# Two attention layers with heads of eight rows: one product for all heads' queries or keys, the rotation kept in the scores' rows, copies in another order

## The diff under test

In `l1x` the eight rows of all 16 heads stand together in 128 columns of weights (`wq8`, `wk8`), so one product makes all queries and one all keys. ScalarE copies 128 columns of queries instead of 512; VectorE spreads the keys over four blocks, each multiplied by a 0/1 column (`own_rows`) that keeps one head of a group of four. The mask enters the scores by four products of one row (bf16, 512 columns) ahead of the scores, and GpSimd multiplies the mask's rows for them. In `l1f` the 24 empty rows take the rotation's other terms: the weights' columns are filled once with the swapped and the plain halves, queries are multiplied by one table and keys by another, and the scores' own sum adds the terms. So one query product of two is gone, one of two key products, one of two multiplications each, and GpSimd's additions; the front has three jobs instead of four. The tables are written by 32 small loads between the context loads and the bias loads. In both lists copies and regrouping steps change places, and in `l1f` the copy of unit 1 goes from ScalarE to VectorE.

```diff
-    dict(name="l1f", units=4, heads=16, dim=8, front=4),
+    dict(name="l1f", units=4, heads=16, dim=8, front=3),
...
     "l1x": dict(
         PE=[("S", 0, "own"), ("OP", 0, "before"), ("F", 1, "next"), ("V", 0, "last"), ("V", 1, "last"), ("V", 2, "last"),
             ("V", 3, "last"), ("F", 2, "next"), ("T", 0, "own"), ("OB", 0, "last"), ("T", 1, "own"), ("F", 3, "next"),
-            ("F", 0, "after"), ("OT", 0, "last"), ("T", 2, "own"), ("T", 3, "own")],
+            ("F", 0, "after"), ("T", 2, "own"), ("OT", 0, "last"), ("T", 3, "own")],
         ACT=[("F", 0, "next"), ("E", 0, "own"), ("SP", 0, "last"), ("E", 1, "own"), ("F", 1, "next"), ("E", 2, "own"),
-             ("F", 3, "next"), ("E", 3, "own"), ("OT", 0, "last"), ("C", 3, "own")],
+             ("E", 3, "own"), ("F", 3, "next"), ("OT", 0, "last"), ("C", 3, "own")],
...
     "l1f": dict(
         PE=[("S", 0, "own"), ("OP", 0, "before"), ("F", 1, "next"), ("V", 0, "last"), ("V", 1, "last"), ("V", 2, "last"),
-            ("V", 3, "last"), ("F", 2, "next"), ("T", 0, "own"), ("OB", 0, "last"), ("T", 1, "own"), ("F", 3, "next"),
-            ("F", 0, "after"), ("OT", 0, "last"), ("T", 2, "own"), ("T", 3, "own")],
-        ACT=[("F", 0, "next"), ("E", 0, "own"), ("SP", 0, "last"), ("E", 1, "own"), ("E", 2, "own"), ("C", 1, "own"),
-             ("E", 3, "own"), ("OT", 0, "last"), ("C", 2, "own"), ("C", 3, "own")],
+            ("V", 3, "last"), ("F", 2, "next"), ("T", 0, "own"), ("OB", 0, "last"), ("T", 1, "own"),
+            ("F", 0, "after"), ("T", 2, "own"), ("OT", 0, "last"), ("T", 3, "own")],
+        ACT=[("F", 0, "next"), ("E", 0, "own"), ("SP", 0, "last"), ("E", 1, "own"), ("E", 2, "own"), ("E", 3, "own"),
+             ("C", 2, "own"), ("OT", 0, "last"), ("C", 3, "own")],
         DVE=[("M", 0, "own"), ("OP", 0, "before"), ("M", 1, "own"), ("M", 2, "own"), ("M", 3, "own"), ("F", 1, "next"),
-             ("F", 2, "next"), ("C", 0, "own"), ("OB", 0, "last"), ("F", 3, "next")],
-        POOL=[("Y", 0, "after"), ("F", 2, "next"), ("F", 3, "next")]),
+             ("C", 0, "own"), ("OB", 0, "last"), ("F", 2, "next"), ("C", 1, "own")],
+        POOL=[("Y", 0, "after")]),
...
+            for g in range(4):
+                for j in range(4):
+                    rows = slice(32 * g + 8 * j, 32 * g + 8 * j + 8)
+                    for table, at in ((cosq1, 4 + j % 2), (sinq1, 4 + j // 2)):
+                        load(table[rows, :], a["cf"][32 * g:32 * g + 8, P * at:P * at + P], in_turns)
...
+                            pool.tensor_tensor(mask_row[t], tile(MASK, b), ones_bf[:, :], ALU.mult)
...
-            pool.tensor_scalar(sinq1[:, :], sin1, 8 ** -0.5, None, ALU.mult).then_inc(step("l1f.tables"), 1)
+            pool.wait_ge(in_turns, 16 * 32)
+            pool.tensor_scalar(cosq1[:, :], cosq1[:, :], 8 ** -0.5, None, ALU.mult)
...
+            for dst, src, at in ((qa, qb, 8), (qa, qa, 16), (qa, qb, 24), (ka, ka, 8), (ka, kb, 16), (ka, kb, 24)):
+                last = pool.tensor_copy(dst[:, :, at:at + 8], src[:, :, 0:8])
+            last.then_inc(step("l1f.tables"), 1)
+            for dst, n in ((wq8, "q"), (wk8, "k")):
+                last = pool.tensor_copy(dst.rearrange("p (g m d) -> p m g d", g=4, m=4),
+                                        w1x[n].rearrange("p (m g r) -> p m g r", m=4, g=4)[:, :, :, 0:8])
...
-                        act.activation(qT[t][:, 0:BANK], bk[:, :], ACT.Identity, scale=8 ** -0.5, bias=ones_at).then_inc(f_drained[r], 1)
+                        act.activation(qT[t][:, 0:P], bk[:, 0:P], ACT.Copy, scale=8 ** -0.5).then_inc(f_drained[r], 1)
...
-                            last = product(0, w1x["q"], 0, 4, yT[t])
+                            last = product(0, wq8, 0, 1, yT[t])
                         if u == 2:
-                            last = product(0, w1x["k"], 0, 4, cT[t])
+                            last = product(0, wk8, 0, 1, cT[t])
...
-                        if u < 3:
-                            last = product(0, w1f[("qa", "qb")[u - 1]], 0, 4, yT[t])
+                            last = product(0, w1f["qa"], 0, 4, yT[t])
                         else:
                             product(0, w1f["ka"], 0, 1, yT[t])
-                            product(P, w1f["kb"], 0, 1, yT[t])
-                            last = pe_.matmul(bk[:, 2 * P:2 * P + 32], yT[t][:, :], w1f["v"], start=True, stop=True)
+                            last = pe_.matmul(bk[:, P:P + 32], yT[t][:, :], w1f["v"], start=True, stop=True)
...
+                        if n == "l1x":
+
+                            for c, bk in enumerate(banks):
+                                one = slice(32 * c, 32 * c + 1)
+                                pe_.matmul(bk[:, :], ones_bf[one, :], mask_row[slot][one, :].unsqueeze(1).to_broadcast([1, HEADS, P]),
+                                           start=True, stop=False, skip_group_check=True)
...
-                        dve.tensor_tensor(split(by[0][:, :], 4), four, over(table[:, :], 4), ALU.mult).then_inc(f_drained[r], 1)
+                        dve.tensor_tensor(split(qT[t][:, 0:BANK], 4), four, over(cosq1[:, :], 4), ALU.mult).then_inc(f_drained[r], 1)
...
-                        dve.scalar_tensor_tensor(split(kT[t][:, 0:BANK], 4), tile(MASK, b).unsqueeze(1).to_broadcast([P, 4, P]), ones_at,
-                                                 four, ALU.mult, ALU.add).then_inc(f_drained[r], 1)
+                        dve.tensor_tensor(split(kT[t][:, 0:BANK], 4), over(bk[:, 0:P], 4), wide(own_rows, HEADS, P), ALU.mult)\
+                            .then_inc(f_drained[r], 1)
...
-                        dve.tensor_tensor(rope_a[1][:, 0:P], bk[:, 0:P], cos1, ALU.mult)
-                        dve.tensor_tensor(rope_b[1][:, 0:P], bk[:, P:2 * P], sin1, ALU.mult)
-                        dve.tensor_copy(V8[t][:, 0:4, 0:8], split(bk[:, 2 * P:2 * P + 32], 4)).then_inc(f_drained[r], 1)
+                        dve.tensor_tensor(kT[t][:, 0:P], bk[:, 0:P], sinq1[:, :], ALU.mult)
+                        dve.tensor_copy(V8[t][:, 0:4, 0:8], split(bk[:, P:P + 32], 4)).then_inc(f_drained[r], 1)
```

More of the change, by code:

```diff
@@ L228, in build @@
         rope_b = [sb(f"rope_b{s}", [P, BANK]) for s in range(2)]
+        wq8, wk8 = rope_a[0][:, 0:P], rope_a[0][:, P:2 * P]
+        mask_row = [rope_b[0][:, 64 * s:64 * s + 64].bitcast(BF16) for s in range(2)]
+        own_rows, own_groups = rope_b[1][:, 0:HEADS], rope_b[1][:, 64:64 + 16].rearrange("p (m g) -> p m g", m=4)
         shifted = [sb(f"shifted{s}", [P, BANK]) for s in range(2)]
@@ L357, in build @@
         summed, added, rec_ready, roped = sem("summed"), sem("added"), sem("rec_ready"), sem("roped")
-        in_bias, csum_made = sem("in_bias"), sem("csum_made")
+        in_bias, csum_made, in_turns = sem("in_bias"), sem("csum_made"), sem("in_turns")
         recip_ready = pair("recip_ready")
@@ L393, in build @@
         front_at, n = {}, 0
-        for name, uses in [("l0x", 4 * B), ("l0f", 7 * B), ("l0m", 6), ("l1x", 4 * B), ("l1f", 4 * B),
+        for name, uses in [("l0x", 4 * B), ("l0f", 7 * B), ("l0m", 6), ("l1x", 4 * B), ("l1f", 3 * B),
                            ("l1m", 6), ("l2x", 4), ("l2m", 4), ("turn_w3", 3), ("routed3", 2)]:
@@ L808, in do @@
                         if n == "l1x":
+                            if not (isinstance(i, int) and 2 * i + s < 2):
+                                pool.wait_ge(scored, unit_no(L, i, s, 0) - L["units"])
+                            pool.tensor_tensor(mask_row[t], tile(MASK, b), ones_bf[:, :], ALU.mult)
                             pool.tensor_tensor(y_tok[t][:, :], y_tok[t][:, :], across(r12), ALU.mult)
@@ L815, in do @@
                         last.then_inc(y_ready[t], 1)
[L816 to L820, removed]
                 return do
@@ L961, in _ @@
             pool.memset(lg[:, :, 8:16], NONE)
-            pool.tensor_scalar(cosq1[:, :], cos1, 8 ** -0.5, None, ALU.mult)
-            pool.tensor_scalar(sinq1[:, :], sin1, 8 ** -0.5, None, ALU.mult).then_inc(step("l1f.tables"), 1)
+            pool.wait_ge(in_turns, 16 * 32)
+            pool.tensor_scalar(cosq1[:, :], cosq1[:, :], 8 ** -0.5, None, ALU.mult)
+            pool.wait_ge(in_w1, 16 * 4)
+            qa, qb = (w1f[n].rearrange("p (h r) -> p h r", r=32) for n in ("qa", "qb"))
+            ka, kb = (w1f[n].rearrange("p (h r) -> p h r", r=32) for n in ("ka", "kb"))
+            for dst, src, at in ((qa, qb, 8), (qa, qa, 16), (qa, qb, 24), (ka, ka, 8), (ka, kb, 16), (ka, kb, 24)):
[4 more added lines that the diff above has]
+                                        w1x[n].rearrange("p (m g r) -> p m g r", m=4, g=4)[:, :, :, 0:8])
+            last.then_inc(step("l1x.weights"), 1)
             pool.wait_ge(step("setup.keys"), 1)
@@ L969, in _ @@
             power("ctx")
+            pool.wait_ge(step("setup.mask"), 1)
             w3 = W3N[:, :].rearrange("p (n m) -> p n m", m=32)
@@ L1411, in front_job @@
                             drained(i, s, 0)
```

(51 more changed lines are left out.)

## The program it belongs to

```python
def _L1_xattn_ref(x, context, context_mask, Wq, Wk, Wv, Wo, bo, g1, b1, g2, b2):
    ...
    q = (xn @ Wq.T).reshape(B, Tx, HEADS, HEAD_DIM)
    k = (cn @ Wk.T).reshape(B, Tc, HEADS, HEAD_DIM)
    v = (cn @ Wv.T).reshape(B, Tc, HEADS, HEAD_DIM)
    scores = jnp.einsum('bqhs,bkhs->bhqk', q, k) / np.sqrt(HEAD_DIM)
    scores = jnp.where(context_mask[:, None, None, :], scores, -jnp.inf)
    attn = jax.nn.softmax(scores, axis=-1)
    out = jnp.einsum('bhqk,bkhs->bqhs', attn, v).reshape(B, Tx, C)
    return out @ Wo.T + bo

def _L1_ffn_ref(x, ln1_w, ln2_w, wqkv, wo, gate_w, w13, w2):
    NH, NKV, HD = 16, 4, 8
    ...
    q = _apply_rope(q, cos, sin)
    k = _apply_rope(k, cos, sin)
    groups = NH // NKV
    k = jnp.repeat(k, groups, axis=2)
    v = jnp.repeat(v, groups, axis=2)
    scores = jnp.einsum('bqhd,bkhd->bhqk', q, k) * scale
    causal = jnp.tril(jnp.ones((S, S), dtype=bool))
    scores = jnp.where(causal[None, None], scores, jnp.finfo(scores.dtype).min)
    probs = jax.nn.softmax(scores, axis=-1)
    attn = jnp.einsum('bhqk,bkhd->bqhd', probs, v).reshape(B, S, NH * HD)
    x = x + jnp.einsum('bso,ho->bsh', attn, wo)
    ...
```

## Baseline

| | before |
|---|---|
| median of 3 runs | 1381.38 us (1377.89 to 1383.59) |
| profiled execution, its own time | 1384.29 us |
| its span | 1382.5 us |
| PE busy | 1206.2 us (87%) |
| DVE busy | 1004.0 us (73%) |
| ACT busy | 891.2 us (64%) |
| POOL busy | 582.2 us (42%) |
| chain that ended last, by engine | PE 59%, ACT 16%, DVE 12%, issue 7% |

### Profiler output for the unedited kernel

How to read it: one execution, slowest core, us unless ns; L and a number is a source line. 1 busy time by engine, 2 the same in 40 slices (tenths; PEclk the granted TensorE clock), 3 DMA queues, 4 the chain that set the end, 5 groups by cost and what they waited for, 6 DMA issues and landing times.

```text
span 1382.5 us, 30489 instructions
## 1 busy us (share of the span) xinstructions
PE 1206.2 (87%) x9899; PEld 941.1 (68%) x9942; DVE 1004.0 (73%) x2234; ACT 891.2 (64%) x2419; POOL 582.2 (42%) x680
## 2 busy tenths in 40 slices
PE   3899889999988999997989999987999998997824
PEld 2677677777766788885777777765788765666513
DVE  3666677766677899996667765586666786887687
ACT  2666456655564799995777776764566546775584
POOL 5800266666653222263221342340777516882100
PEclk9999999999999999998999999999999999998967
DMA  8000000000001556640000010000422017660001
GB/s 287 13 9 8 17 2 2 0 0 0 0 2 58 191 211 208 215 174 1 2 0 1 1 42 0 0 1 28 150 85 95 0 31 184 185 163 1 1 0 31
DMA packets 37446, 82.98 MB, mean 60 GB/s; under 512 B 5074, under 2 KB 18514, under 8 KB 37236
## 3 DMA queue, kind: packets, MB, share of 16 engines
q1 hardware_dynamic: 37364, 81.94, 19.0%
HBM read 80.27 MB, written 1.64 MB: 59 GB/s over the span
## 4 chain that ended last, share of the span: by engine, by line
PE 59%; ACT 16%; DVE 12%; issue 7%; SPq 2%; POOL 2%; DMA 1%; ACTq 0%; DVEq 0%; POOLq 0%
PE score_bank L1600 16%; ACT h_all L1052 11%; PE score_bank L1461 6%; PE f_bank L1634 6%; PE f_bank L1378 5%; PE turn_bank L1477 4%; PE out_bank L1517 3%; PE turn_bank L1634 3%; PE out_bank L1634 3%; PE out_bank L1486 3%; SPq L564 2%; PE score_bank L1452 2%; DVE top_score L1941 1%; PE f_bank L1401 1%; PE out_bank L1526 1%
## 5 line engine op out<-in xcount | busy, mean ns | idle before, releaser
L1052 ACT ACTIVATE h_all<-score_bank,top_score 128x128 f32<-128x128 f32 x896 | 282.7, 402 | 118.7 <-DVE top_score L1941 118.6
L1600 PE MATMUL score_bank<-parts 128*128 128x512 f32 x1040 | 296.8, 403 | 12.1 <-DVE h_parts L2150 8.5
L1600 PEld LDWEIGHTS score_bank<-parts 128*128 128x128 f32 x1040 | 193.2, 191 | 77.0 <-DVE h_parts L2150 19.0
L1941 DVE TENSOR_REDUCE top_score<-score_bank 128x4 f32<-128x512 f32 x224 | 143.0, 681 | 133.2 <-PE score_bank L1461 133.2
L2150 DVE TENSOR_TENSOR h_parts<-score_bank,h_parts 128x512 fp32r<-128x512 f32 x260 | 178.2, 685 | 2.5 <-ACT h_parts L1167 2.2
L1167 ACT ACTIVATE h_parts<-score_bank 128x512 fp32r<-128x512 f32 x260 | 155.8, 599 | 33.5 <-DVE score_bank L2134 8.7
L1477 PE MATMUL turn_bank<-CF,h_all 128*128 128x128 f32 x512 | 82.0, 283 | 40.7 <-DVE work L1953 22.8
L746 POOL TENSOR_TENSOR small<-small,half_neg 128x4 f32<-128x4 f32 (+4 forms) x25 | 37.7, 1510 | 183.2 <-DVE small L1914 86.5
L1477 PEld LDWEIGHTS turn_bank<-CF,h_all 128*128 128x128 f32 x512 | 55.4, 142 | 67.2 <-ACT h_all L1052 22.0
L771 POOL TENSOR_TENSOR h_all<-h_all,prob_rec 128x512 f32<-128x512 f32 x64 | 66.6, 1049 | 70.5 <-DVE prob_rec L1945 70.3
L1461 PEld LDWEIGHTS score_bank<-work 32*128 32x128 f32 (+1 forms) x2304 | 78.9, 189 | 22.9 <-issue 22.1
(11 more groups left out here) (405 smaller groups left out, 2789.2 us busy)
## 6 DMA issues: line engine op xcount, KB each, us to landing
work<-gates_l0m SPq DMA_DIRECT2D x62, 512.0 KB, 4.0
W0X<-gates_l2m SPq DMA_DIRECT2D x32, 256.0 KB, 3.9
CTX<-gates_l2m SPq DMA_DIRECT2D x32, 256.0 KB, 3.8
wset<-in_l0m SPq DMA_DIRECT2D x32, 128.5 KB, 3.6
W0X<-gates_l1m SPq DMA_DIRECT2D x8, 512.0 KB, 3.8
wset<-in_l1m SPq DMA_DIRECT2D x8, 384.0 KB, 4.5
CTX<-gates_l1m SPq DMA_DIRECT2D x6, 512.0 KB, 3.8
big<-in_w0f SPq DMA_DIRECT2D x4, 512.0 KB, 8.0
```

Source lines behind the costliest of these rows:

```text
L1052: last = act.activation(held[c][:, P * m:P * m + P], score_bank[c][:, P * m:P * m + P], ACT.Exp, bias=top_score[c][:, m:m + 1], **sums)
L1600: last = pe_.matmul(bk[:, :], wt, y[:, x], start=(part == 0), stop=(part == len(parts_of) - 1))
L1941: dve.tensor_reduce(top_score[c][:, :], split(score_bank[c][:, :], HEADS), AX_X, ALU.max, negate=True)\
```

## On the chip

The kernel now needs 1.7% less time.

| | before | after |
|---|---|---|
| median | 1379.64 us (4 runs, 1376.42 to 1383.59) | 1354.95 us (4 runs, 1352.99 to 1357.12) |
| ratio | | 0.9829, 95% interval 0.9804 to 0.9854 |
| profiled execution: span | 1382.5 us | 1353.5 us |
| PE busy | 1206.2 us (87%) | 1165.6 us (86%) |
| DVE busy | 1004.0 us (73%) | 989.8 us (73%) |

The kernel became faster by 24.7 us; the interval of the ratio makes that 20 to 27 us. The two layers are measured in the trace from score product to score product. First the kernel before, chain of waits (start us, us, what): the first turn of the cross layer's tokens, the first and the last batch of each layer, and between them two rows ten batches apart.

The account below looks back on a forecast made before the run. The prediction took a ring through TensorE and ScalarE to bound both eight-row-head layers; 10 (cross) + 7 (causal) + 2.5 (first cross batch) - 4 (loads), about 16 us, gave 1365 us, range 1352 to 1381.

Parts of the forecast that it names:

- The ring through ScalarE: Both layers with eight-row heads: the cycle runs through TensorE and ScalarE, from scores through exponentials and copies to next scores.
- The causal layer's term: Causal layer: the 0.66 us copy between the exponentials leaves the chain, 0.45 of it expected to count, 7 us in all.
- the one that stood at nothing: Causal layer: the second query product and GpSimd's additions were taken to be off the chain, so no gain was counted.
- The cross layer's term: Cross layer: smaller query product and shorter copies, less the mask products, net 0.7 us a batch, 10 us over fifteen cycles.
- The smaller query product: Cross layer: the four-head query product falls from 1.02 us to about a quarter, counted as 0.5 us a batch.
- The narrow query copy: Cross layer: ScalarE's query copy shrinks from 0.58 us by about 0.3 a batch.
- The order of the value copy: Cross layer: the value copy, 0.17 us, goes behind the last exponentials.
- The mask products: Cross layer: four new products a batch on four row groups add about 0.3 us if they overlap.
- The case for a slower kernel: Mask products one after another (1.08 us a batch), loads delaying by 8 us: time about 1391 us; slower given chance 0.09.
- The loads: 32 small loads ahead of four older ones hold the queue 16 to 24 us; 4 us charged to the layer's start.
- The start of the cross layer: First cross batch: its two products at half clock take 3.77 us, of which 2.5 us go.

## Looking back

### Why the prediction was right on the side and short on the size

The main cause of the 24.7 us: the cycle of both layers of eight-row heads, the time from one batch's score products to the next's, is held by a ring through ScalarE, and the change takes ScalarE's copies out from between its exponentials. In the causal layer the new order of copies brings 0.49 of the 0.60 us a batch by itself, and nothing is gained without it. A query product put back costs nothing there and 0.09 us a batch in the cross layer, where one product for all heads pays mostly through the narrower copy that ScalarE makes of its result (0.29 us a batch).

- **The ring through ScalarE, right.** In the causal layer the cycle fell from 9.57 to 8.97 us. With the old order of copies put back into the changed kernel it was 9.57 again and the time 1366.58 us against 1354.95; with a four-block query product put back it stayed at 8.97 and the time at 1353.71, though TensorE was then busy for 96% of the layer.
- **The causal layer's term, right in its step, short in its sum: forecast 7 us, measured 9.35.** The term was the copy between the exponentials, 0.66 in the chain, counted at 0.45 a batch. The stretch in which it stood, from the end of the weighing to the last turn of probabilities, fell from 4.34 to 3.86 us, by 0.48: 7.2 us over fifteen batches. The step that failed is the one that stood at nothing: from the last turn to the next batch's scores it went from 1.10 to 0.98, 1.8 us over fifteen batches. With the old order in the changed kernel that stretch is 1.10 again, and with the new order alone in the kernel before it is 1.11, so it takes both halves of the change. It falls in about every second batch only, and why is not known.
- **The cross layer's term, right in sum, wrong in its parts: forecast 10 us, measured 9.3.** The smaller query product was to bring 0.5 us a batch. With four products put back, the cycle grew by 0.09, since the weighing then waits for VectorE's addition of the output, a wait that the product had hidden. The narrow query copy was to bring 0.3: widened to 512 columns again it cost 0.29. The change also dropped its bias operand, and a copy as wide as before takes 0.49 of the chain without it, 0.58 with it; that 0.09 was not tried alone. The order of the value copy was to bring 0.17: put back, it cost 0.14. Together these make 0.6 us, where the cycle fell by 0.64 with the price of the mask products already paid; so 0.1 to 0.2 us a batch has no part to its name.
- **The mask products, right that they overlap.** Four take 0.33 to 0.40 us in the chain, and the score products behind them shrink from 1.10 to 0.89, so the net price read from the chain is 0.1 to 0.2, under the 0.3 that I charged; no run leaves them out. The 0.81 that I took for three full-height products covers the last three of four. The case for a slower kernel, 1.08 a batch one after another, did not come about.
- **The loads, wrong: forecast 4 us lost, measured none.** I took an issue time of 0.5 to 0.75 us from four loads of another shape (0.76 each). The 32 new ones took 0.4 each, the four old ones behind them were issued 3.7 us before the front job began, and that job kept its distance to the scores ahead of it, 3.43 us.
- **The start of the cross layer, right: forecast 2.5 us, measured 2.1.** The first batch's two front products, at a granted clock of 0.50, went from 3.77 to 1.21 us; with the mask products behind them, the way from the first turned tokens to the first scores went from 7.02 to 4.89.

Summed over the trace, 2.1 + 9.3 + 1.0 (the seam between the layers, not counted in the forecast) + 9.35 make 21.8 us, inside the interval of 20 to 27. The medians differ by 3 us more, which were not traced to a cause, and the two profiled executions by 7.2 more: 29.0 us in all, 3.2 of them ahead of the cross layer and 4.0 behind the causal one. The stretch ahead varies between the executions, from 629.1 to 633.4 us over eight traces; the one behind took 448.0 to 452.2 us in the six traces with the changed products, and 455.7 and 459.1 in the two without them, so it may hold a part of the gain; no run here shows that. The forecast's terms made 15.5 us, 9.2 less than was measured: 4 us charged for loads that cost nothing, 2.4 in the causal layer, 1 in the seam and those 3, less 1.1 by which the cross layer and its start fell short. In the kernels with the old causal order, the wide copy and the old cross order put back, too, the time grew by 2.1 to 2.6 us more than the cycles make (11.6 against 9.0, 6.5 against 4.4, 4.7 against 2.1), and that was not traced either.

On the ring through ScalarE, the Trainium skill's "Trainium Kernel Development and Optimization" (Performance Expectations) says that matmul busy time is a bad measure of how near a kernel is to its roofline, because matmuls are pipelined; this case's trace agrees that it is a bad measure, with a layer that stays at 8.97 us a batch at 97.39 and at 106.07 busy of 110 us. The reason seen here is another one, a cycle that other engines hold.

The order and the other half of the change are not fully separable: the kernel before with the new orders alone had a causal cycle of 9.08 us, not 8.97, and took 1373.7 us, 6.9 less than before. What the change drops thus gives about 0.1 us a batch. Fewer multiplications on VectorE, which leave room for its new copy, are the likely part, since the query product put back costs nothing; that was not tried alone.

### What to carry to other kernels

Find the engine whose steps follow one another around the ring, and ask of each of its instructions whether the next batch waits for it; in the causal layer a new order of copies, with one taken out from between two such steps, was worth 0.5 us a batch, where dropping some 1 us of products from an engine that was busy for over 90% was worth nothing. When a step leaves the chain, look for the wait that it was hiding (here the output addition) before its whole time is counted. Count the records of a row against its weight loads before an idle time in front of it is read as a wait: here a product's record was missing in it. Take the issue time of a transfer from one of the same shape.

### What the runs showed of the hardware

Four products of one row each and 512 columns, in four row groups and four banks, took 0.33 to 0.40 us together, where products of full height and as many columns went through at about 0.26 each (four in 1.03). "TensorE: Matmul & The Clock Gate" of the Trainium skill (Why this matters for your kernels) states that products in distinct row groups run concurrently; the trace agrees.

ScalarE's copy of 512 columns took 716 ns with a bias operand, in the kernel before, and 623 ns without, in the changed kernel with the wide copy put back; the two copies also differ in the function (Identity and Copy). "ScalarE: Activation LUTs" of the Trainium skill (What ACT_TABLE_LOAD costs) puts about 93 ns on such an operand, and the two runs differ by 93.
